# Attention groups with 72-row stacks placed by DMA through memory

## The diff under test

The parts of a group lie together per row tile (5 heads x 3 parts x 8 = 120 columns) and are turned once, in four matmuls. ScalarE copies the turned parts of two groups into SQ; SyncE stores them to memory and loads them back, so that each row lands in its places in the 72-row stacks QT and KT (8 loads per pair). VectorE negates the maxima in the reduction; GpSimd splits them into three parts; they are turned in one matmul, stored, and loaded into rows 72 to 74 of QT. Each side has 11 units of up to 512 columns instead of 16, and three banks instead of two. The groups are unrolled, with waits on constants in place of registers. The values have their column of ones from the projections on. The first experts' weights are loaded in their own stage, after its normalised rows are stored.

```diff
-STAGE = [("TK", 0, 1), ("K", 0, 0), ("V", 3, -1), ("Q", 0, 1), ("Q", 1, 1), ("OC", 0, -1), ("TM", 2, 0), ("Q", 2, 1),
...
+SLOT = [("E", 0, 0), ("T", 0, 6), ("S", 0, 2), ("V", 3, -1), ("S", 1, 2), ("E", 1, 0), ("O", 0, -1), ("S", 2, 2),
+        ("E", 2, 0), ("M", 0, 1), ("L", 0, 5), ("L", 1, 4), ("MR", 0, 1), ("S", 3, 2), ("E", 3, 0), ("N", 0, -1), ("S", 4, 2), ("E", 4, 0), ("V", 0, 0),
+        ("S", 5, 2), ("E", 5, 0), ("S", 6, 2), ("E", 6, 0), ("S", 7, 2), ("E", 7, 0), ("S", 8, 2), ("E", 8, 0),
+        ("V", 1, 0), ("S", 9, 2), ("E", 9, 0), ("S", 10, 2), ("E", 10, 0), ("V", 2, 0), ("P", 0, 2)]
+S_UNITS = [(0, 0, 4), (1, 0, 2), (1, 2, 4), *((2, a, a + 1) for a in range(REP)), *((3, a, a + 1) for a in range(REP))]
+E_UNITS = [*((0, a, a + 1) for a in range(REP)), *((1, a, a + 1) for a in range(REP)), (2, 0, 2), (2, 2, 4), (3, 0, 4)]
...
+        def slots(step):
+
+            for k in range(-6, GROUPS + 1):
+                for what, n, off in SLOT:
+                    if 0 <= k + off < GROUPS:
+                        step(what, n, k + off)
...
+        @block.sync
+        def _(sp):
+            def step(what, n, g):
+                m, half = divmod(g, 2)
+                if what == "M":
+                    sp.wait_ge(s["m_out"], g + 1)
+                    sp.dma_start(scratch["m"][g], NT[:, half, :]).then_inc(m_stored[half], 16)
+                elif what == "MR":
+                    sp.wait_ge(m_stored[half], 16 * (m + 1))
+                    sp.dma_start(QT[STACK:QW, m % RING, :, half, :],
+                                 scratch["m"][g].rearrange("(k a t) n -> k a (t n)", k=PARTS, a=REP)
+                                 ).then_inc(m_stacked[half], 16)
+                elif what == "T" and half == 1:
+                    sp.wait_ge(s["q_out"], g + 1)
+                    sp.dma_start(scratch["q"][m], SQ[:, m % 2].rearrange("p g n -> p (g n)")).then_inc(q_stored[m % 2], 16)
+                elif what == "L" and half == 1:
+                    rows = scratch["q"][m].rearrange("(h r) n -> r h n", h=REP + 1)
+                    done = stacked[m % RING]
+                    if n == 0:
+                        sp.wait_ge(q_stored[m % 2], 16 * (m // 2 + 1))
...
+                    if n == 0:
+                        for x in range(PARTS):
+                            sp.dma_start(QT[x * ROWS:(x + 1) * ROWS, m % RING].rearrange("p a g n -> p a (g n)"),
+                                         rows[:, 0:REP, :]).then_inc(done, 16)
+                    for x in (0,) if n == 0 else (1, 2):
+                        cut = (PARTS - x) * HD
+                        first = x * ROWS
+                        k = KT[:, m % RING].rearrange("p g n -> p (g n)")
+                        sp.dma_start(k[first:first + cut, :], rows[x * HD:ROWS, REP, :]).then_inc(done, 16)
+                        if x:
+                            sp.dma_start(k[first + cut:first + ROWS, :], rows[0:x * HD, REP, :]).then_inc(done, 16)
...
+                src, part = neg[:, half], nm[:, half]
+                pool.tensor_copy(part[:, 0], src).then_inc(s["split_made"], 1)
+                pool.wait_ge(s["split_made"], made + 1)
+                pool.tensor_tensor(rest[:], src, part[:, 0], ALU.subtract).then_inc(s["split_made"], 1)
+                pool.wait_ge(s["split_made"], made + 2)
+                pool.tensor_copy(part[:, 1], rest[:]).then_inc(s["split_made"], 1)
+                pool.wait_ge(s["split_made"], made + 3)
+                pool.tensor_tensor(part[:, 2], rest[:], part[:, 1], ALU.subtract).then_inc(s["split_made"], 1)
...
+                    dve.tensor_reduce(neg[:, g % 2].rearrange("p (a i) -> p a i", i=ST)[:, a0:a1, i],
+                                      by_head(bank_s[at % BANKS_S], a1 - a0, (i + 1) * P), AX_X, ALU.max,
+                                      negate=True).then_inc(s["max_made"], 1)
...
+                if n == 0:
+                    pe.wait_ge(m_stacked[half], 16 * (m + 1))
+                if at >= BANKS_E:
+                    pe.wait_ge(s["p_made"], at - BANKS_E + 1)
+                bank = bank_e[at % BANKS_E]
+                for a in range(a0, a1):
+                    at0 = (a - a0) * width
+                    pe.matmul(bank[:, at0:at0 + width], KT[:, m % RING, half, j * P:(j + 1) * P],
+                              QT[:, m % RING, a, half, j * P:S], start=True, stop=False)
+                    mm = pe.matmul(bank[:, at0:at0 + P], identb[:], maskk[:], start=False, stop=True)
+                mm.then_inc(s["e_psum"], 1)
...
+                elif what == "T":
+                    bank = x_bank(s["q_out"], g + 1)
+                    for t in range(ST):
+                        mm = pe.matmul(bank[0:W5, t * P:(t + 1) * P],
+                                       parts[:, g, t], identb[:], start=True, stop=True)
+                    mm.then_inc(s["q_turned"], 1)
+                elif what == "M":
+                    pe.wait_ge(s["split_made"], 4 * (g + 1))
+                    pe.matmul(x_bank(s["m_out"], g + 1)[0:PARTS * HT, 0:P],
+                              nm[:, g % 2].rearrange("p k n -> p (k n)"), identb[:],
+                              start=True, stop=True).then_inc(s["m_turned"], 1)
...
+            if "up_src" in W:
+                for e in range(E):
+                    sp.dma_start(W["up"][:, e], W["up_src"][:, e]).then_inc(W["up_loaded"], 16)
             sp.wait_ge(stored, 16 * B)
...
-                        if 1 in run:
-                            for e in range(MOE0.E):
-                                sp.dma_start(up0[:, e], d["m0_up"][:, e]).then_inc(W0["up_loaded"], 16)
```

More of the change, by code:

```diff
@@ L202, in attention_projections, with _ @@
         s = {n: sem(n) for n in names}
+        columns = sem("columns")
         raise_all(nc, s.values())
         block = stack.enter_context(nc.Block())
+        @block.gpsimd
+        def _(pool):
+            pool.memset(values[:], 0.0).then_inc(columns, 1)
+            pool.wait_ge(columns, 1)
+            pool.memset(values[:, :, :, HD:HD + 1], 1.0).then_inc(columns, 1)
         ROPE, SPLIT = 4, 4
@@ L339, in attention_groups @@
+        QT = sb("QT", [QW, RING, REP, 2, S], BF16)
+        KT = sb("KT", [QW, RING, 2, S], BF16)
+        neg = sb("neg", [P, 2, HT])
+        rest = sb("rest", [P, HT])
+        nm = sb("nm", [P, 2, PARTS, HT], BF16)
+        NT = sb("NT", [PARTS * HT, 2, P], BF16)
+        PT = sb("PT", [P, PTS, REP * S])
         O = sb("O", [P, S])
         rden = sb("rden", [P, ST, REP])
-        bank_t = [ps(f"bank_t{i}", [P, S]) for i in range(2)]
-        bank_s = [ps(f"bank_s{i}", [P, S]) for i in range(2)]
@@ L343, in attention_groups @@
-        bank_e = [ps(f"bank_e{i}", [P, S]) for i in range(2)]
+        bank_s = [ps(f"bank_s{i}", [P, S]) for i in range(BANKS_S)]
+        bank_e = [ps(f"bank_e{i}", [P, S]) for i in range(BANKS_E)]
         bank_o = ps("bank_o", [P, S])
[L345 to L348, removed]
+        bank_x = ps("bank_x", [P, S])
@@ L349, in attention_groups @@
+        names = ["ones", "q_turned", "q_out", "s_psum", "max_made", "split_made", "m_turned", "m_out", "e_psum",
+                 "p_made", "av_psum", "o_made", "o_turned", "rden_made", "ao_made"]
         s = {n: sem(n) for n in names}
-        raise_all(nc, s.values())
+        q_stored, m_stored, m_stacked = ([sem(f"{n}{i}") for i in range(2)] for n in ("q_stored", "m_stored", "m_stacked"))
+        stacked = [sem(f"stacked{i}") for i in range(RING)]
+        nc.all_engine_barrier()
         block = stack.enter_context(nc.Block())
[L353 to L367, removed]
+        def slots(step):
[3 more added lines that the diff above has]
+                        step(what, n, k + off)
@@ new lines, in by_head @@
+        def by_head(bank, heads_n, n):
+            return bank[:, 0:heads_n * n].rearrange("p (a n) -> p a n", n=n)
+        @block.sync
[18 more added lines that the diff above has]
+                        sp.wait_ge(q_stored[m % 2], 16 * (m // 2 + 1))
+                        if m < RING:
+                            sp.wait_ge(s["ones"], 1)
+                        else:
+                            sp.wait_ge(s["p_made"], UNITS * (2 * (m - RING) + 2))
+                    if n == 0:
[9 more added lines that the diff above has]
+                            sp.dma_start(k[first + cut:first + ROWS, :], rows[0:x * HD, REP, :]).then_inc(done, 16)
+            slots(step)
@@ new lines, in _, with step @@
+            pool.memset(KT[:], 1.0).then_inc(s["ones"], 1)
+            def step(what, n, g):
+                if what != "P":
+                    return
+                half, made = g % 2, 4 * g
+                pool.wait_ge(s["max_made"], UNITS * (g + 1))
+                if g >= 2:
+                    pool.wait_ge(s["m_turned"], g - 1)
+                src, part = neg[:, half], nm[:, half]
[6 more added lines that the diff above has]
```

(204 more changed lines are left out.)

204 lines of the change are left out of this document (22 added, 182 removed), and 9 rows, old and new, of tables (DVE_STAGE, STAGE).

## What the kernel has to compute

```python
q = (x @ wq.T).reshape(bs, seq_len, 32, 8).transpose(0, 2, 1, 3)
k = (x @ wk.T).reshape(bs, seq_len, 8, 8).transpose(0, 2, 1, 3)
v = (x @ wv.T).reshape(bs, seq_len, 8, 8).transpose(0, 2, 1, 3)
q, k = _apply_rope(q, cos, sin), _apply_rope(k, cos, sin)
k, v = jnp.repeat(k, 4, axis=1), jnp.repeat(v, 4, axis=1)
attn = jnp.einsum('bhqd,bhkd->bhqk', q, k) * SCALE
attn = jnp.where(causal, -jnp.inf, attn)
attn = jax.nn.softmax(attn, axis=-1)
out = jnp.einsum('bhqk,bhkd->bhqd', attn, v)
out = out.transpose(0, 2, 1, 3).reshape(bs, seq_len, 256)
return out @ wo.T
```

## The kernel as it stood

| what | us | share of the span |
|---|---|---|
| profiled span | 1760.8 | |
| time, median of three runs | 1762.43 | |
| TensorE matmul busy | 1488.8 | 85% |
| VectorE busy | 856.0 | 49% |
| ScalarE busy | 591.8 | 34% |
| GpSimd busy | 416.1 | 24% |

### Its profile

How to read it: one execution, slowest core, us unless ns; L and a number is a source line. 1 busy time by engine, 2 the same in 40 slices (tenths; PEclk the granted TensorE clock), 3 DMA queues, 4 the chain that set the end, 5 groups by cost and what they waited for, 6 DMA issues and landing times. The chain is left out here.

```text
span 1760.8 us, 28716 instructions
## 1 busy us (share of the span) xinstructions
PE 1488.8 (85%) x8544; PEld 947.0 (54%) x8545; DVE 856.0 (49%) x2371; ACT 591.8 (34%) x1331; POOL 416.1 (24%) x513
## 2 busy tenths in 40 slices
PE   4599999999986999997999998098787874897993
PEld 2255555555545555554666666055555564655662
DVE  5777777777754411111222222538676774522223
ACT  1367777777761210011222221031212210212331
POOL 0011111111100060001222221133333341064772
PEclk9789999999998899998999999599999996699997
DMA  8000000000001400002111110520000000501235
GB/s 334 1 2 0 0 0 0 0 0 0 0 1 55 166 1 0 0 0 72 38 37 36 36 36 27 177 102 1 0 1 1 1 1 1 158 1 54 95 96 179
DMA packets 36260, 75.21 MB, mean 43 GB/s; under 512 B 8780, under 2 KB 20876, under 8 KB 34060
## 3 DMA queue, kind: packets, MB, share of 16 engines
q1 hardware_dynamic: 25900, 51.94, 8.4%
q0 software_dynamic: 10304, 22.59, 4.2%
HBM read 56.86 MB, written 17.64 MB: 42 GB/s over the span
## 5 line engine op out<-in xcount | busy, mean ns | idle before, releaser
L403 DVE TENSOR_REDUCE attn_mx<-attn_bank_s 128x1 f32<-128x128 f32 (+3 forms) x512 | 236.9, 482 | 94.0 <-PE attn_bank_s L517 92.7
L469 ACT ACTIVATE attn_PT<-attn_bank_e 128x256 f32<-128x256 f32 (+3 forms) x512 | 205.4, 433 | 81.2 <-PE attn_bank_e L530 80.8
L1175 PE MATMUL m0r_gu<-m0w_up,m0r_xgT 128*128 x468 | 175.2, 524 | 0.0
L515 PE MATMUL attn_bank_s<-attn_KT,attn_QT 72*128 72x128 bf16 (+3 forms) x512 | 149.1, 311 | 9.9 <-DVE attn_mx L403 1.4
L528 PE MATMUL attn_bank_e<-attn_QM,attn_KT 75*128 75x256 bf16 (+3 forms) x512 | 150.8, 304 | 2.8 <-ACT attn_PT L469 1.3
L973 PE MATMUL m0s_gu<-m0s_XT,m_w_shared_gu 128*128 (+1 forms) x320 | 141.1, 602 | 0.0
L1175 PEld LDWEIGHTS m0r_gu<-m0w_up,m0r_xgT 128*128 128x128 f32 x468 | 86.4, 191 | 77.4 <-issue 75.4
L1125 DVE TENSOR_TENSOR m0r_h<-m0r_silu,m0r_gu 128x640 f32<-128x640 f32 x39 | 32.0, 821 | 184.4 <-ACT m0r_silu L1099 184.4
L517 PE MATMUL attn_bank_s<-maskq,identb 128*128 128x128 bf16 x512 | 111.8, 224 | 0.0
L530 PE MATMUL attn_bank_e<-maskk,identb 128*128 128x128 bf16 x512 | 111.5, 221 | 0.0
L515 PEld LDWEIGHTS attn_bank_s<-attn_KT,attn_QT 72*128 72x128 bf16 x512 | 49.4, 98 | 99.1 <-DVE attn_mx L403 64.9
(11 more groups left out here) (291 smaller groups left out, 2914.4 us busy)
## 6 DMA issues: line engine op xcount, KB each, us to landing
m0w_up<-m_up SPq DMA_DIRECT2D x8, 1280.0 KB, 21.4
m1w_up<-m_up SPq DMA_DIRECT2D x4, 1408.0 KB, 13.7
m0r_pair<-m_y SPq DMA_DIRECT2D x16, 256.0 KB, 3.5
m1r_pair<-m_y SPq DMA_DIRECT2D x16, 256.0 KB, 3.9
m_w_down_early<-m_down SPq DMA_DIRECT2D x4, 768.0 KB, 6.8
m_w_down_early<-m_down SPq DMA_DIRECT2D x4, 704.0 KB
m_w_shared_gu<-m_shared_gu SPq DMA_DIRECT2D x2, 1280.0 KB, 7.5
X<-L_attn_x SPq DMA_DIRECT2D x4, 512.0 KB, 5.8
```

What stands on the lines that cost most here:

```text
L403: dve.tensor_reduce(mx[:, n:n + 1], bank_s[n % 2][:, 0:(i + 1) * P], AX_X, ALU.max).then_inc(s["max_made"], 1)
L469: act.activation(PT[:, j % 2, a, 0:S - j * P], bank_e[a % 2][:, 0:S - j * P], ACT.Exp, scale=SCALE).then_inc(s["p_made"], 1)
L515: pe.matmul(bank[:, 0:(i + 1) * P], QT[0:COMB, a, i * P:(i + 1) * P], KT[0:COMB, parity, 0:(i + 1) * P], start=True, stop=False)
L1175: mm = pe.matmul(gu[:, i, 0:n], xgT[:, u % 2, c * P:(c + 1) * P], W["up"][:, bass.ds(e, 1), c, col:col + n].rearrange("p a n -> p (a n)"), ...
```

## On the chip

The kernel now needs 3.6% less time.

The kernel takes 1698.87 us (median of four runs, 1697.96 to 1702.29); the kernel before took 1762.13 us beside it. The ratio is 0.9639, 95% interval 0.962 to 0.9658: about 63 us faster. The profiled execution spans 1696.2 us.

What follows compares the result with a forecast made beforehand. The 32 attention groups set their stage's time, TensorE-bound after the change at a period of about 10.5 us, from 13.3. 30 x 2.8 = 84 us, plus 4, minus about 8: 80 us less, 1682 us, range 1655 to 1722.

Steps and rivals of the forecast that it cites:

- the turns to be on the path: Group stage, TensorE: 36 turns per group become 5, taking about 2.1 us of TensorE away.
- shorter waits for the maxima: TensorE ahead of the scores by query: three score banks and fewer, wider units recover about 0.7 of 2.9 us per group.
- ScalarE's copies: Group stage: ScalarE loses most of 2.3 us of copies per group.
- VectorE's work: Group stage: VectorE loses its 1.4 us of copies per group and the splitting.
- the term of 2.8 us per group: Group stage: saving per group, taken 30 times for 84 us; period from 13.3 to about 10.5 us.
- the rows of maxima to reach their places in time: Store, load and the pair's loads on one queue: about 6.5 us against some 7 us of slack; small waits allowed.
- The rival in which they wait behind the pair's loads in every slot: Rows of maxima late in every slot: period about 13.7 us, kernel 1785 us; a slower end was given 0.05.
- 8 us for filling: Start of the group stage: store and load precede the first scores, about 8 us charged for filling and draining.
- 4 at the start: First block's end: about 4 of the 6.26 us spent issuing expert loads come back.
- the later expert loads: Expert weights loaded later are needed only after the shared expert, so nothing was charged.

## Looking back

### Why the prediction was right in its direction and too large in its gain

The main cause of the measured 63 us is work taken from TensorE and ScalarE in every group: 31 turning matmuls and the copies that emptied them from PSUM. With as many matmuls put back alone the kernel took 1735.4 us, with five copies on ScalarE and five reductions on VectorE per group alone 1735.7 us, with all of it 1762.3 us, a ratio of 0.999 (0.9979 to 1.0002) to the kernel before. The period of a group is 13.33 us before, 11.24 after and 13.12 with that work back. That the whole time came out equal is partly luck: up to the first load of the routing stage, which follows the attention, 59.0 of 63.5 us were back, and the rest was lost behind the attention, where nothing was put back.

The forecast was 1682 us within 1655 to 1722; 1698.9 us were measured. Point by point:

- It expected the turns to be on the path, with 2.1 us per group. They are, with 1.31 us: so much did 31 matmuls put back add. The term was sized from a record of eight turns, 0.61 us, which lasts beyond the start of the next matmul (31 turns at that price are 2.4 us and not 2.1); a turn takes 0.055 us of the order, 31 are 1.7 us, and part of that fell into waits that were there anyway: TensorE's idle time per group fell from 0.61 to 0.29 us with them.
- It expected 0.7 us from shorter waits for the maxima, through a third bank and wider units. The wait ahead of the scores by query did fall, from 2.9 to 2.1 us per group. But going back to two banks cost 0.16 us and to 16 units 0.14 us, far less than 0.7. And the change brought a wait that the forecast did not have: 0.56 us ahead of the turning of the results, because turned maxima and turned results share one bank that ScalarE empties late. With ScalarE's copy of the summed values one unit earlier that wait was 0.22 us, the period 10.88 and the time 1691.0 us.
- It counted ScalarE's copies as removed without giving them a price of their own, and it counted the four of query stacks alone, 2.3 us per group, where ScalarE made seven, 4.1 us, of which two are left. They have a price: with five copies put back at two different places the period grew by 0.95 (with reductions beside them, and one long period among them) and 0.86 us. VectorE's work, in the forecast beside it, has none: with the reductions alone the period stayed at 11.24 us. So the term of 2.8 us per group, which was 2.09, was too large and also wrongly made up.
- It expected the rows of maxima to reach their places in time: TensorE's matmuls waited 0.6 us for them in the whole kernel, once. The rival in which they wait behind the pair's loads in every slot (1785 us; its own terms, 0.4 us in 30 groups and 8 us of filling, make 1782) did not come about.
- It charged 8 us for filling and took back 4 at the start. The first projection began 3.1 us earlier and the first scores 1.8 us later, about 5 us of filling; the group stage ended 63.8 us earlier, against 65 us from the period. The size was about right. TensorE's granted clock averaged 0.72 from 100 to 120 us, as against 0.91 in the kernel before, and 1.00 (2.4 GHz) from 120 to 150 us in both, so more of that early stretch ran at the lower of its two levels (1.2 and 2.4 GHz).
- It charged nothing for the later expert loads. The stretch from the start of routing to the first routed matmul took 248.6 us before and 249.1 after.

That the copies count on an engine with idle time needs a word. In the kernel after ScalarE is busy 154.89 of 250 us, with the copies put back at the second place 191.60 of 250. It is not full, but its order is fixed: in some stretches units stand back to back, and a copy there delays what TensorE needs next, in one place the bank for the results, in the other the exponentials for the product with the values. Two places were tried; that every place would cost as much is not shown. Nor is it shown that the removed copies cost in the kernel before what the copies put back cost here: TensorE was idle for only 0.28 us per group there, and for 0.80 with everything put back, so the same work meets other waits. What the waits on constants and the unrolled order bring was not tried alone: 0.21 us per group are left for them, the units and the banks together.

The Trainium skill, in "TensorE: Matmul & The Clock Gate", section "Back-to-back issue gap", gives about 56 ns from one matmul of 128 columns to the next as the isolated gap, and about 81 ns in a stream of weight loads and matmuls. This trace agrees with the first, 0.055 us, in just such a stream. By the second, 31 turns would be an estimated 2.5 us; the measured distance, which makes it 1.7 us, decides.

### What to carry to other kernels

Price a removed instruction in a pipelined stream by the distance from its start to the next one's, not by its recorded length, and give every engine that loses work a term of its own, tested by putting the work back. An engine that idles a third of the time can still lengthen the period where its fixed order puts more work ahead of what another engine waits for. Compare such kernels by the end of the changed stage as well as by the whole time. When stages start to share a bank, look at who empties it and what stands ahead of that.

### What the runs showed of the hardware that was not expected

The way through memory and back, about 1 MB per pair of groups, cost the steady state no wait of TensorE: from 100 to 430 us it waited for no transfer. The windows answer of the kernel after (stretch; length; busy us and count of TensorE, weight loads, VectorE, ScalarE, GpSimd; granted clock, DMA share, GB/s):

```profile
150.00:400.00 250.00, 236.37 (x2324) 131.29 (x2322) 158.05 (x290) 154.89 (x312) 18.28 (x88) 1.00 0.20 47
```

47 GB/s ran beside the groups with the granted clock at 1.00 (2.4 GHz), and a store of 12 KB to memory landed in 1.3 us. TensorE is busy 236.37 of 250 us, 95%, and with 31 matmuls per group more, 1.31 us per period, 244.31 of 250. A turn is recorded as 0.22 us where the next matmul can start 0.055 us after it, so waits can hide in such a sum. The Trainium skill, in "Perfetto Trace Analysis", section "Identifying the Most-Contended Engine", calls matmul busy time a poor measure of the distance to the peak, since the matmuls are pipelined; no run here measures that distance.
